# The own half's residual, routing logits and first gate picks moved to earlier steps of the attention loop

**Profiler page.** How to read it: one execution, slowest core, us unless ns; L and a number is a source line. 1 busy time by engine, 2 the same in 40 slices (tenths; PEclk the granted TensorE clock), 3 DMA queues, 4 the chain that set the end, 5 groups by cost and what they waited for, 6 DMA issues and landing times.

```text
span 396.7 us, 8865 instructions; the slowest of 8 cores (392.4 to 396.7 us)
## 1 busy us (share of the span) xinstructions
PE 357.8 (90%) x1914; PEld 276.5 (70%) x1914; DVE 294.5 (74%) x855; ACT 292.8 (74%) x856; POOL 238.3 (60%) x425
## 2 busy tenths in 40 slices
PE   6978999999999989988888999996988888999991
PEld 6756668777878777766666777654767666888871
DVE  3868977788887876778668898647985667778764
ACT  4548888989889878876588666675585677788862
POOL 1084689999999889874735101000466547877874
PEclk9969999999999999999999999999999999999997
DMA  6866316381817065725313212400020145523230
GB/s 157 205 169 167 108 55 202 116 269 52 263 56 255 13 194 206 240 107 212 108 33 73 62 42 55 132 5 0 2 107 1 49 165 212 192 83 154 106 108 15
DMA packets 27974, 47.12 MB, mean 119 GB/s; under 512 B 2065, under 2 KB 22930, under 8 KB 23826
## 3 DMA queue, kind: packets, MB, share of 16 engines
q1 hardware_dynamic: 27778, 46.54, 36.8%
q10 hardware_dynamic: 144, 0.00, 0.0%
HBM read 26.81 MB, written 16.91 MB: 110 GB/s over the span
## 4 chain that ended last, share of the span: by engine, by line
PE 56%; DVE 13%; issue 10%; POOL 10%; ACT 9%; DVEq 1%; POOLq 0%; ACTq 0%
PE bank L551 12%; PE bank L553 10%; PE bank L552 10%; PE bank L628 4%; PE bank L777 4%; PE bank L808 4%; PE bank L795 3%; DVE ot L1460 3%; ACT vt L1020 3%; PE bank L638 2%; DVE vt L1445 2%; PE bank L640 2%; PE bank L639 2%; ACT ot L1054 2%; POOL vt L1706 1%
## 5 line engine op out<-in xcount | busy, mean ns | idle before, releaser
L1445 DVE SCALAR_TENSOR_TENSOR vt<-bank,gate,vt 128x128 f32<-128x128 f32 x256 | 72.3, 343 | 31.4 <-ACT vt L1020 31.3
L1020 ACT ACTIVATE vt<-bank,gate 128x128 f32<-128x128 f32 x256 | 73.6, 385 | 11.8 <-PE bank L553 6.9
L1706 POOL TENSOR_TENSOR vt<-vt 128x256 f32<-128x256 f32 x64 | 47.5, 742 | 43.8 <-DVE vt L1445 43.7
L1054 ACT ACTIVATE ot<-bank,gn 128x128 f32<-128x128 f32 x192 | 55.1, 379 | 12.4 <-PE bank L553 11.1
L1460 DVE SCALAR_TENSOR_TENSOR ot<-bank,gn,ot 128x128 f32<-128x128 f32 x184 | 51.5, 341 | 6.4 <-ACT ot L1054 6.1
L551 PE MATMUL bank<-wv,xhl 128*128 128x512 f32 x108 | 45.2, 419 | 5.4 <-DVE ot L1460 2.9
L1489 DVE TENSOR_TENSOR pt<-bank,pt 128x512 fp32r<-128x512 f32 x48 | 32.9, 686 | 19.0 <-ACT pt L1042 18.9
L1528 DVE TENSOR_REDUCE mmax<-bank 128x1 f32<-128x512 f32 x64 | 41.1, 686 | 6.4 <-PE bank L777 6.0
L1135 ACT ACTIVATE pm<-bank 128x512 f32<-128x512 f32 x64 | 34.4, 605 | 14.7 <-PE bank L795 14.5
L551 PE MATMUL bank<-wo,chl 128*128 128x512 f32 x96 | 39.4, 411 | 5.5 <-ACT ot L1054 1.5
L552 PE MATMUL bank<-wv,xhl 128*128 128x512 f32 x108 | 43.6, 403 | 0.0
(11 more groups left out here) (201 smaller groups left out, 863.0 us busy)
## 6 DMA issues: line engine op xcount, KB each, us to landing
wv_split<-wv SPq DMA_DIRECT2D x8, 1024.0 KB, 5.8
wo_split<-wo SPq DMA_DIRECT2D x8, 1024.0 KB, 8.3
wo<-wo_split SPq DMA_DIRECT2D x8, 1024.0 KB, 4.9
wv<-wv_split SPq DMA_DIRECT2D x6, 1024.0 KB, 7.9
rawv<-in_L_ffn_v_w SPq DMA_DIRECT2D x8, 512.0 KB, 6.6
rawo<-in_L_ffn_o_w SPq DMA_DIRECT2D x8, 512.0 KB, 9.0
wv_third<-wv_split SPq DMA_DIRECT2D x2, 1024.0 KB, 6.2
alone_k<-qk SPq DMA_DIRECT2D x28, 64.0 KB, 2.0
```

Of the source, the lines that this page charges most:

```text
L1020: last = activation(vt[:, w % 2, e * P:(e + 1) * P], o[:, e * P:(e + 1) * P], ACT.Copy, scale=gate[:, f, k, h * E + e:h * E + e + 1])
L1054: last = activation(ot[:, u % 3, e * D:(e + 1) * D], o[:, e * D:(e + 1) * D], ACT.Copy, scale=gn[:, j % 2, k, e:e + 1])
L1445: last = v.scalar_tensor_tensor(o, p[:, e * P:(e + 1) * P], gate[:, f, k, h * E + G + e:h * E + G + e + 1], o, ALU.mult, ALU.add)
L1706: own.link(g_.tensor_tensor(a[:, 0:2 * P], a[:, 0:2 * P], a[:, 2 * P:4 * P], ALU.add))
```

**Starting point.**

| | us |
|---|---|
| median of 3 runs | 396.37 (396.01 to 398.24) |
| the profiled execution's own time | 398.22 |
| its span, slowest core (core 0) | 396.7 |
| spans of the 8 cores | 392.4 to 396.7 |
| PE busy (matmul) | 357.8 (90%) |
| DVE busy | 294.5 (74%) |
| ACT busy | 292.8 (74%) |
| POOL busy | 238.3 (60%) |

**Reference program.**

```python
def get_sel_gate(x, w, route_scale):          # H = 8 heads, E = 8 experts, K = 2
    logits = jnp.einsum('bsd,ed->bse', x, w)
    probs = jax.nn.sigmoid(logits.reshape(B, S, H, E))
    vals, idx = jax.lax.top_k(probs, K)
    vals = vals / jnp.clip(vals.sum(-1, keepdims=True), 1e-09) * route_scale
    return (jax.nn.one_hot(idx, E) * vals[..., None]).sum(-2)

def ffn(x):
    gate_v, gate_o = get_sel_gate(x, sel_v_w, rs), get_sel_gate(x, sel_o_w, rs)
    q, k = x @ q_w per head, x @ k_w per head
    v = jnp.einsum('bshep,bshe->bhsp', jnp.einsum('bsd,hedp->bshep', x, v_w), gate_v)
    ctx = softmax(q @ k * SCALE) @ v
    return jnp.einsum('bshep,hepd->bsd', ctx[:, :, :, None, :] * gate_o[..., None], o_w)

x = x + 0.5 * ffn(layernorm(x))
x = x + attention(layernorm(x))               # 16 heads, W_qkv, b_qkv, W_out, b_out
x = x + 0.5 * ffn(layernorm(x))
```

**Modification.** It alters the order of instructions only. In the loop the own half's projection moves from step 67 to 66, its residual from 69 to 67 (on VectorE now ahead of the last `add_maxima`, step 68), normalisation from 72 to 70, transposition from 73 to 72, logits from 75 to 74. At step 74 TensorE lays the logits between the gathers of keys 2 and 3 instead of behind both. ScalarE lays the exponential ahead of that step's `turned_exp`. VectorE adds one and does six of the eleven picks at step 75, ahead of the `over_sums` of step 79; the other five follow the loop, with the last `over_sums`, the other half's residual and its normalisation laid among or behind them.

```diff
-BACK_STEP, PROJECT_STEP, RESIDUAL_STEP, XN_STEP, XT_STEP, LOGITS_STEP = (FIRST_SUMS + i for i in (2, 4, 6, 9, 10, 12))
+BACK_STEP, PROJECT_STEP, RESIDUAL_STEP, XN_STEP, XT_STEP, LOGITS_STEP = (FIRST_SUMS + i for i in (2, 3, 4, 7, 9, 11))
+EARLY_PICKS = 6
@@ TensorE, the loop
                     for c in keys if unit_at(s, step) is not None else ():
+                        if s == LOGITS_STEP and c == keys[1]:
+                            prep_logits(1, (0,), TILES_RANGE[0])
                         gathered(unit_at(s, step), c)
@@
-                if s == LOGITS_STEP:
-                    prep_logits(1, (0,), TILES_RANGE[0])
@@ ScalarE, the loop
+                if s == LOGITS_STEP + 1:
+                    prep_exp(1, TILES_RANGE[0])
                 if 0 <= s - LAG < STEPS:
                     turned_exp(s - LAG)
                 if unit_at(s, COPY_STEP) is not None:
                     copy_out(unit_at(s, COPY_STEP))
-                if s == LOGITS_STEP + 1:
-                    prep_exp(1, TILES_RANGE[0])
@@ VectorE, the loop and behind it
                 if s == XT_STEP + 1:
                     commit_first_half()
-            plus_one(2)
-            for s in range(PICKS):
+                if s == LOGITS_STEP + 1:
+                    plus_one(2)
+                    for i in range(EARLY_PICKS):
+                        pick(2, i)
+            for s in range(EARLY_PICKS, PICKS):
                 pick(2, s)
                 for i in TOTALS_AT.get(s, ()):
                     total(2, i)
-                if s == 2:
+                if s == 7:
                     over_sums(len(UNITS) - 1)
                     query(H)
-                if s == 6:
+                if s == 9:
                     residual(1)
-                if s == 8:
-                    invert(2, 1)
-                    normalise(2, 1)
+            invert(2, 1)
+            normalise(2, 1)
             for s in range(WEIGHTS):
                 weight(2, s)
             commit_x(2)
```

**Effect.** Run time stayed within half a per cent, down by 0.32%.

The kernel after takes 395.6 us (median of 20 runs) against 396.84 us of the kernel before in the same comparison: ratio 0.9968, 95% interval 0.9953 to 0.9982, so 1.3 us faster (0.7 to 1.9). The ratio leaves out two far slower runs of the kernel before (416.26 and 425.29 us), while the medians are of all 20. 395.1 us was predicted. The profiled execution took 395.93 us, its span is 394.4 us on the slowest core, and the spans of the 8 cores are 391.5 to 394.4 us.

What follows compares the result with a forecast made beforehand. VectorE was taken to bound the hand-over from attention to second feed-forward block; some 2.4 us leave it, about half becomes waiting, values start near 274.8 instead of 275.98, gaining 1.1 to 1.3 us: 395.1 us, range 393.6 to 396.5.

Steps and rivals of the forecast that it cites:

- VectorE is the bound of the hand-over: From attention to second feed-forward block: VectorE idles 2.83 us before 264.49, then works almost without a gap until 275.40.
- the own half's exponential would come near 261.3 us on core 0: Inside the attention: exponential between two gathers near 261.3, so six picks of about 0.5 us fill VectorE's idle 2.83 us.
- the work leaving the last stretch: Between the other half's residual (269.35) and the gates: three picks and five operations of the totals leave, some 2.4 us.
- the gates would come near 273.9 us: End of the own half's gate search on VectorE: near 273.9 us, where the kernel before stored the gates at 275.40.
- The forecast time of the values: ScalarE's gated values start near 274.8 us instead of 275.98, behind the other half's exponential: a gain of 1.1 to 1.3 us.
- about half of it turns into a wait for others: Ahead of the gated values: about half of the 2.4 us becomes a wait for ScalarE and TensorE.
- the last `over_sums` would stay where it was: End of the attention: last over_sums and second turning back stay where TensorE puts them, near 266.7 us.
- the other half's residual gain 0.3 us and its exponential up to 0.2 us: Behind the attention: residual, at 269.35, gains only about 0.3 us; ScalarE's exponential, 274.49 to 274.87, moves 0.2 at most.
- the delayed addition of maxima: In the attention: residual now ahead of the last addition of maxima, part of the adverse case ending attention some 2 us later.
- The strongest way to the other side: Late first-half exponential, picks ahead of the bank-freeing over_sums: attention some 2 us later, 398.5 us; chance of slower 0.06.

**Why the prediction was right, and where its steps missed.**

395.1 us was predicted and 395.6 us measured; against the kernel before, 1.3 us less were forecast and 1.3 us measured. The times below count on each core from a mark that lies ahead of everything the change moves, the start of the reciprocal of unit 4's `over_sums` on VectorE, and are medians of the 8 cores of a profiled execution.

The main cause of the gain: seven operations of the own half's gate search (the adding of one and six picks) went from a place where VectorE was the bound, between the end of the attention and the first gated values of the second block, into a wait of 2.8 us that VectorE had inside the attention. The stretch from the other half's residual to the gates shrank from 6.47 to 4.30 us, ScalarE's wait of 1.1 us for the gates vanished, the first values began 0.96 us sooner behind the mark (22.51 instead of 23.47) and the program ended 0.93 us sooner (143.22 instead of 144.15). With the early picks taken back and the moved steps kept, the kernel was 1.0 us slower than before (ratio 1.0025) and ended 1.61 us later than with them.

That the forecast gain and the measured one agree to 0.1 us is in part luck. The chain of the profile gives 0.93 us, and the prediction had 1.1 to 1.3 on it. Both lie within the interval of the run times (0.7 to 1.9 us), and no run shows a cause for the 0.4 us between the chain and the 1.3.

Point by point:

- That VectorE is the bound of the hand-over: right. TensorE's clock, of which the prediction says nothing, is not: with idle matmuls laid into TensorE's 2.03 us wait ahead of the first score, the score behind it ran at 0.47 and 0.39 us a matmul, where cores that had fallen to the lower clock took 0.77 and 0.63, and the other half's gates ended at 33.86 instead of 33.88 us.
- That the own half's exponential would come near 261.3 us on core 0, so that six picks fill VectorE's wait: right. It came at 8.88 us behind the mark, which is 261.4 on that scale, and 10.75 before.
- That the work leaving the last stretch is worth some 2.4 us on VectorE: nearly right. The busy times of the three picks and five operations add up to 2.39 us; the stretch shrank by 2.17.
- That the gates would come near 273.9 us on core 0: its own terms give another time. They ended at 275.83 before, and less 2.4 and 0.3 us that is 273.1. Measured, on that scale, it was 274.1. The forecast time of the values does not hang on it, since it goes by the exponential.
- That about half of it turns into a wait for others, the other half's exponential on ScalarE above all: right, and shown. The gates ended at 21.58 us and the values began at 22.51, behind that exponential; with the values laid ahead of it they began at 21.73 and the end came 0.76 us sooner.
- That the last `over_sums` would stay where it was, the other half's residual gain 0.3 us and its exponential up to 0.2 us: wrong, and this is the step that failed. The last `over_sums` came 0.61 us later, the residual 0.44 and the exponential 0.25. Without these 0.25 us the values would have gained 1.21 us, within the 1.1 to 1.3 that were forecast, and not 0.96.
- Why it came later: the logits are now laid ahead of product 60 of the attention's 64 products of keys and queries. Three banks serve these in turn, so product 63 waits until ScalarE has taken the exponential of product 60. In the kernel with the moved steps alone, TensorE waited 0.43 us there; with logits and exponential put behind product 60 that wait was gone and the last `over_sums` went from 14.80 back to 14.32 us, 0.48 of the 0.65 us. The early picks have no part in it: without them it is 14.80, with them 14.76. The other 0.17 us are not shown by a run; in the trace of that kernel TensorE waits 0.22 us for ScalarE's copy `oT`, ahead of which the own half's exponential stands there, while in the kernel before it stands behind it.
- Not the delayed addition of maxima, which had looked the likelier danger (1.40 us later in the kernel after): with the own half's residual put behind it, it came back by 0.96 us, while the first product that needs it started at 5.7 us behind the mark in either place. The attention ended 0.62 us later still, since the residual was late.
- The strongest way to the other side that the prediction named, picks standing ahead of the `over_sums` that frees a bank, exists, but needs the exponential to be late. With the early picks alone, on the old steps, that `over_sums` went from 11.98 to 14.55 us and the end 0.6 us back, and 1.3 us on three cores. With the steps moved it went to 12.69 only. So the two halves of the change need each other: the moved steps cost 0.68 us by themselves, the early picks 0.6 us or more by themselves, and together they save 0.93 us.

**What to carry to other kernels.**

When small dependent steps sit on the chain between two stages, look for an idle stretch of the same engine further ahead and ask what must come sooner for them to fit there; then expect the gain to be cut by the next consumer's other input, here an exponential that stood ahead of the values in program order. In a pipelined loop on an engine that works in program order, a short product laid ahead of one whose result frees a bank can hold up the loop by most of its own time (here 0.48 us for a group that kept TensorE busy for 0.6 to 0.7 us); laid behind it, with its reader behind that product's reader, at most 0.17 us were left here. With 8 cores, count from a mark ahead of the change on each core: differences of 0.2 us could be read that way, while the run times scatter by over 1 us.

**What the runs showed of the hardware that was not expected.**

A wait of TensorE of the same length cost some cores the clock and others not. Ahead of the first score all 8 cores of the kernel before waited 2.02 to 2.03 us: cores 1 and 5 took 0.47 us for the first matmul behind it and 0.39 to 0.40 for the next two, the others went to 0.63 us within the first three. With the early picks on the old steps, a wait of 1.9 us ended with a mean granted clock of 0.66 to 0.72 in the stretch from 264 to 268 us on cores 4, 6 and 7 (full matmuls of 0.63 instead of 0.39 us, the lower of the two levels, 1.2 GHz instead of 2.4) and of 1.00 on the other five. The Trainium skill, "TensorE: Matmul & The Clock Gate", Part 1, section "What's actually happening", says that the activity window behind the gate runs freely and does not start anew with the kernel, so that the moment of a change shifts from case to case; the split between cores with equal waits agrees with that, though no run here tests it. Whether such a drop costs anything depends on the place: 0.05 us at most at the score (other half's gates at 33.83 to 33.88 us on all cores), where VectorE was the bound, and 0.7 to 0.8 us ahead of the projection, which was on the chain.
